# One exponential per head for a pair of tiles, and the gather's pieces one place later, in a graph attention kernel

**Profiler page.** The page is one execution under the profiler, slowest core; times in us unless marked ns, Lnnn a source line. Parts: engine busy times, 40 slices in busy tenths (PEclk is TensorE's granted clock), DMA queues, the critical chain, the costliest instruction groups (busy, mean ns, idle before and its releaser), DMA issues.

```text
span 1956.2 us, 29738 instructions
## 1 busy us (share of the span) xinstructions
PE 1722.1 (88%) x8978; PEld 781.7 (40%) x8978; DVE 1615.0 (83%) x1608; ACT 1505.9 (77%) x1547; POOL 373.3 (19%) x283
## 2 busy tenths in 40 slices
PE   4799999999999999999999999999999835699996
PEld 2233333333333333333333333333333224599896
DVE  3788888888888888888888888888888959576665
ACT  2688888888888888888888888888888823577665
POOL 2322222222222222222222222222222101000000
PEclk9799999999999999999999999999999966799998
DMA  3111111111111111111111111111111010687774
GB/s 135 65 43 43 43 43 53 51 47 44 43 43 43 43 43 43 43 46 53 51 43 43 43 43 43 43 43 43 43 54 54 9 45 0 246 271 267 238 268 129
DMA packets 44880, 145.88 MB, mean 75 GB/s; under 512 B 4892, under 2 KB 9884, under 8 KB 44700
## 3 DMA queue, kind: packets, MB, share of 16 engines
q1 hardware_dynamic: 44692, 143.30, 22.0%
q10 hardware_dynamic: 160, 2.23, 0.4%
HBM read 140.92 MB, written 4.59 MB: 74 GB/s over the span
## 4 chain that ended last, share of the span: by engine, by line
PE 66%; DVE 17%; issue 10%; ACT 2%; DVEq 2%; DMA 1%; POOL 1%; SPq 1%; ACTq 0%; POOLq 0%
PE ps L421 27%; PE ps L432 16%; DVE big L794 12%; PE ps L415 12%; PE ps L521 10%; ACT big L657 1%; DVEq L794 1%; DVE stat L948 1%; DVE big L1026 1%; PE ps L394 0%; ACT big L678 0%; DVE big L1046 0%; DMA big<-pick 0%; PE ps L403 0%; DVEq L792 0%
## 5 line engine op out<-in xcount | busy, mean ns | idle before, releaser
L794 DVE SCALAR_TENSOR_TENSOR big<-ps,low_d,fifth 128x1024 f32<-128x1024 f32 x1024 | 1256.3, 1278 | 176.2 <-PE ps L421 169.0
L575 ACT ACTIVATE big<-big,w_exp 128x1024 f32<-128x1024 f32 x1024 | 1154.8, 1146 | 242.3 <-DVE big L794 227.5
L421 PE MATMUL ps<-q_rows,pick_sb 128*128 (+1 forms) x2048 | 764.9, 465 | 96.0 <-DVE big L794 95.7
L421 PEld LDWEIGHTS ps<-q_rows,pick_sb 128*128 128x128 f32 x2048 | 321.9, 189 | 701.4 <-DVE big L794 578.3
L432 PE MATMUL ps<-big,h_tile 128*32 128x512 f32 x4096 | 546.5, 606 | 9.3 <-POOL h_tile L340 7.3
L329 POOL TENSOR_TENSOR fifth<-fifth,adj_in 128x1024 f32<-128x1024 f32 x130 | 309.7, 2383 | 708.7 <-DVE fifth L722 708.2
L521 PE MATMUL ps<-fifth,big 128*128 (+1 forms) x2048 | 236.7, 279 | 14.3 <-DVE big L1026 14.2
L415 PE MATMUL ps<-adj_in,id 128*128 128x512 f32 x512 | 247.1, 605 | 1.6 <-DVEq L776 1.6
L521 PEld LDWEIGHTS ps<-fifth,big 128*128 128x128 f32 x2048 | 235.4, 196 | 16.3 <-issue 15.3
L1026 DVE SCALAR_TENSOR_TENSOR big<-agg,big 128x1024 f32<-128x1024 f32 x128 | 153.8, 1223 | 81.0 <-ACT big L678 80.3
L678 ACT ACTIVATE big<-agg,stat 128x1024 f32<-128x1024 f32 x128 | 156.3, 1238 | 64.9 <-PE ps L521 64.6
(11 more groups left out here) (101 smaller groups left out, 269.6 us busy)
## 6 DMA issues: line engine op xcount, KB each, us to landing
adj_in<-adjT SPq DMA_DIRECT2D x130, 512.0 KB, 3.4
agg<-adjT SPq DMA_DIRECT2D x128, 512.0 KB, 4.6
big<-xT SPq DMA_DIRECT2D x4, 512.0 KB, 6.3
hid_dram<-agg ACTq DMA_DIRECT2D x1, 2048.0 KB, 8.5
out<-big SPq DMA_DIRECT2D x8, 256.0 KB, 4.5
big<-pick SPq DMA_DIRECT2D x1, 512.0 KB
rows_sb<-rows SPq DMA_DIRECT2D x1, 256.0 KB
fuse_sb<-fuse SPq DMA_DIRECT2D x1, 128.0 KB
```

The source lines that it names most:

```text
L421: last = nc.tensor.matmul(z_ps[:, q, b, :], pick_sb[:, h, :], q_rows[:, bass.ds(ib * IB + b * HALF, HALF)], start=False, stop=True, skip_g ...
L575: nc.scalar.activation(weights[:, q, h, :], weights[:, q, h, :], ACT.Exp, scale=w_exp[:, h:h + 1]).then_inc(weight_ready, 1)
L794: nc.vector.scalar_tensor_tensor(out=weights[:, q, h, :], in0=z_ps[:, q, :, :].rearrange("p b n -> p (b n)"), scalar=low_d[:, bass.ds((jt ...
```

**Timings so far.**

- time, median of 3: 1956.91 us (1956.42 to 1962.46)
- the profiled execution's own time: 1958.21 us
- span of its trace: 1956.2 us
- TensorE busy (matmul): 1722.1 us (88%)
- VectorE busy: 1615.0 us (83%)
- ScalarE busy: 1505.9 us (77%)
- GpSimd busy: 373.3 us (19%)
- chain that ended last: TensorE 66%, VectorE 17%, issue 10%, ScalarE 2%

**Reference program.**

```python
h = (x @ W.T).reshape(n, H, D)                      # H = 8 heads, D = 16
attn = a_src[:, None, :] + a_dst[None, :, :] + adj[:, :, None] * edge_W[:, 0] + edge_b
attn = jnp.where(adj[:, :, None] > 0, attn, -jnp.inf)
attn = softmax(leaky_relu(attn, 0.2), axis=1)
h_out = jnp.einsum('ijh,jhd->ihd', attn, h).reshape(n, H * D)
y = layernorm(h_out @ fuse_W.T + fuse_b)
x = layernorm(x + relu(y))
# second layer: softmax of adj * score over the edges, weights @ x, residual, layernorm
```

**Patch.** One exponential now takes both tiles of a head, 2048 columns, and signals once; it starts when the scores of both tiles are there. The gather waits for that signal. The pieces of heads 4 to 7 of the pair before stand at places 3, 4, 6 and 8 (before: 2, 4, 6, 8), those of heads 0 to 3 at 10, 12, 14 and 15 (before: 9, 11, 13, 15).

```diff
+LATE = {3: (0, 0), 4: (0, 1), 6: (1, 0), 8: (1, 1)}
+EARLY = {10: (0, 0), 12: (0, 1), 14: (1, 0), 15: (1, 1)}
...
             def gather(kp, q, g, b, start, stop):
                 if b == 0:
-                    pe.wait_ge(weight_ready, kp * SLOTS + 2 * (g * HG + HG - 1) + q + 1)
+                    pe.wait_ge(weight_ready, kp * H + g * HG + HG)
...
                     next_head(ib, q, h)
-                    if s == 2 and second:
+                    if s == 3 and second:
                         pe.wait_ge(agg_ready[1], ib * NH)
-                    if s in (2, 4, 6, 8) and (previous or not start):
-                        gather(kp - 1, (s - 2) // 4, 1, (s - 2) // 2 % 2, second, start)
-                    if s == 9 and start and previous:
+                    if s in LATE and (previous or not start):
+                        gather(kp - 1, LATE[s][0], 1, LATE[s][1], second, start)
+                    if s == 10 and start and previous:
                         pe.wait_ge(agg_ready[0], ib * NH)
-                    if s in (9, 11, 13, 15):
-                        gather(kp, (s - 9) // 4, 0, (s - 9) // 2 % 2, start, stop)
+                    if s in EARLY:
+                        gather(kp, EARLY[s][0], 0, EARLY[s][1], start, stop)
...
             def pair(ib, kp, r, previous=False):
-                for s in range(SLOTS):
-                    h, q = s // 2, s % 2
-                    act.wait_ge(score_ready, SC0 + kp * SLOTS + s + 1)
-                    nc.scalar.activation(weights[:, q, h, :], weights[:, q, h, :], ACT.Exp, scale=w_exp[:, h:h + 1]).then_inc(weight_ready, 1)
-                    if s == 2 and previous:
+                for h in range(H):
+                    act.wait_ge(score_ready, SC0 + kp * SLOTS + 2 * h + 2)
+                    nc.scalar.activation(weights[:, :, h, :], weights[:, :, h, :], ACT.Exp, scale=w_exp[:, h:h + 1]).then_inc(weight_ready, 1)
+                    if h == 1 and previous:
                         leave(ib - 1, 0)
-                    if s == 9 and previous:
+                    if h == 4 and previous:
                         leave(ib - 1, 1)
-                    if s in (10, 12):
-                        q = (s - 10) // 2
-                        both_signs(kp * 2 + 2 + q, (r + 2 + q) % AHEAD)
+                    if h in (5, 6):
+                        both_signs(kp * 2 + h - 3, (r + h - 3) % AHEAD)
```

**Outcome.** Change in run time: +2.6%.

The kernel with the change took 2008.67 us (median of 4, 2006.35 to 2011.0) beside 1957.38 us for the kernel before: a ratio of 1.0257 (95% interval 1.0235 to 1.0278), slower by 51 us. The span of the trace is 2004.6 us, 48.4 us more than before.

What follows compares the result with a forecast made beforehand. TensorE and VectorE, passing two score buffers, were taken to bound the kernel. About 0.8 us for the places plus 0.3 to 0.5 us of stall, 1.15 us over 64 pairs, made 74 us: 2030 us, range 1988 to 2046 us.

Steps and rivals of the forecast that it cites:

- What bounds the kernel there: Where the change acts, TensorE and VectorE pass two score buffers back and forth; ScalarE is off this path.
- The empty wait at place 3: Ahead of selection 3, TensorE's wait, formerly filled by the first late piece except 0.24 us, becomes 1.2 us idle.
- The price of the places: Gather pieces at their new places: selection 4 slips from 1024.50 to about 1025.0; about 0.8 us a pair is lost.
- The wait for the merged exponential: At the early piece at place 10, TensorE arrives before head 3 is ready: a stall of 0.3 to 0.5 us a pair.
- The sum: Over the whole kernel, 64 pairs at 1.15 us cost 74 us, giving 2030 us.
- The way to the other side: New places fill the waits of 0.46 us, half of TensorE's 96 us of waits goes: 1910 us; chance of faster 0.08.

**Why the prediction was right on the direction, and where its sizes were off.**

In a pair of tiles TensorE does selection matmuls at 16 places, 0 to 15 (selection 4 is that of place 4, score 4 what VectorE makes of it, and so on). Each selection fills one of two PSUM buffers, and has to wait until VectorE has done the score of two places before, which frees that buffer. Behind some of them stands a piece of the gather, about 1.0 us of work.

The main cause of the 51 us is one piece of the gather, moved from place 2 to place 3, so from in front of a selection for whose buffer TensorE has to wait anyway to behind it. Moved alone in the kernel before, it made it slower by 29 us (1988.07 against 1959.42 us); put back alone in the changed kernel, that took 1975.29 us, where the change as it is took 2008.67. The second cause is the merged exponential: with the places of the change but one exponential for each tile the kernel took 1986.16 us, so merging costs the remaining 20 to 25 us. The two costs don't add up from each part alone: merged, with all pieces at their old places, the exponential cost 67 us (2025.96 us).

- **What bounds the kernel there: right.** The prediction said that TensorE and VectorE set the pace together through two score buffers and that ScalarE does not. Merging took 130 us of work off ScalarE (1154.8 to 1025.2 us of exponentials), and the kernel became slower by 51 us. What counts is not how much work ScalarE has, but when a head's weights are ready: with all pieces at their old places TensorE waited 0.93 us a pair for the merged exponential.
- **The empty wait at place 3: right in mechanism.** The prediction said that the late piece had filled a wait that VectorE sets, and that one place later TensorE stands idle for 1.2 us. After the change it stands 1.22 us there, and the selection at place 3 still starts 6.32 us into each pair of tiles; before, with the piece in front of it, it started after 6.33 us. Before, seven of the eight pieces, each about 1.0 us, followed that point, now all eight do.
- **The price of the places: right up to place 4, over-sized behind it.** The prediction took about 0.8 us a pair for the new places. Measured with the new places alone, a pair went from 23.44 to 23.89 us, 0.45 us. The start was right: selection 4 was to slip by 0.5 us, and with only the first late piece moved it comes 0.46 us later (7.98 us into the pair, before 7.52). Of the 1.0 us of work that came behind place 3, about half was taken up by TensorE's wait of 0.46 us ahead of selection 4, which closed. The step that missed is the next one: the loss was to grow to 0.8 us by the end of the pair, and it did not grow. It is 0.45 us at selection 8 (13.08 against 12.63 us into the pair) and 0.45 us at the end. Why following both engines place by place gave 0.35 us too much stays open. Some of the durations were long: four scores in 4.86 us were counted as 1.215 us each, though within such a run one follows the other after (4.86 - 1.28) / 3 = 1.19 us, with 1.28 us for one alone, and a selection was counted as 0.73 us, though two in a row take 1.32 to 1.34 us where neither waits. It is not shown that these made the 0.35 us.
- **The early pieces' own move: no cost.** With only the first late piece moved the pair took 23.89 us, and with the early pieces moved from places 9, 11, 13, 15 to 10, 12, 14, 15 as well, 23.89 us again. With the merged exponential the same move is worth a lot: with the merged exponential and the pieces where they were, the kernel took 2025.96 us, and with the early ones moved 1975.29. At place 9 TensorE waited 0.93 us for the exponential, at place 10 it waits 0.19 to 0.20.
- **The wait for the merged exponential: right in mechanism, near in size by luck.** The prediction put 0.3 to 0.5 us on the early piece at place 10. Next to the same places with single exponentials that piece starts 0.29 us later (16.40 against 16.11 us into the pair), and the pair is 0.28 us longer (24.17 against 23.89): the delay comes through to the end whole. The prediction had it as the difference of two times, both counted from the end of score 7, the last score that the piece needs, and both too long. TensorE was to reach the piece after about 2.1 us; one score and one selection by the prediction's own durations make 1.95 us (1.215 + 0.73), and with single exponentials, where nothing held it up, TensorE started the piece 1.90 us after score 7 (1026.00 less 1024.10; the four scores from 1020.43 end at 1025.29, the last of them 1.19 us after score 7). The weights were to be ready after 2.3 us plus handoffs (the signals from engine to engine); with the merged exponential the piece started 2.17 us after score 7 (1038.25 less 1036.08, read the same way from the four scores of 1032.41). The two errors cancel almost wholly. The second has a plain source: the merged exponential was taken as twice 1.146, 2.3 us, and lasts 2.00 us. The Trainium skill, "ScalarE: Activation LUTs", section "What ACT_TABLE_LOAD costs", gives an activation with immediate scale and bias as 186 ns plus 0.833 ns a column and adds 93 ns for each operand given as a pointer to a 128 x 1 column; for this one, whose scale is such a column, that is an estimate of 1985 ns at 2048 columns and 1132 ns at 1024. The trace agrees, with 2002 and 1146 ns: the fixed part is paid once, not twice.
- **The sum: right in sign and range, high in size.** 64 pairs at 1.15 us were to make 74 us. A pair became longer by 0.73 us, 47 us in all, the two parts added (0.45 and 0.28); the prediction had 0.8 and 0.35 for them. Of the 51 us timed, 4 lie outside these 64 equal pairs or in the spread of the runs; that was not followed further.
- **The way to the other side: did not happen.** Half of the waits of TensorE for scores were to vanish at the new places. Its idle time ahead of the selections rose from 96.0 to 129.3 us. The wait of 0.46 us ahead of selection 4 did close, but the one ahead of selection 3 grew from 0.24 to 1.22 us.

**What to carry to other kernels.**

Where two engines pass buffers back and forth, put other work in front of the instruction whose time the partner engine sets, and compare how far into the period that instruction starts: here it was 6.3 us in all six kernels, so a piece in front of it was free and the same piece behind it cost 0.45 us each time round. Merging two instructions on an engine with slack saved a fixed cost here that was worth nothing, and held the first half's result back until both halves were done; price it by when the consumer can start, and move the consumer first (here 67 us of cost shrank to 16). Where waits followed decide a size, follow the kernel before in the same way too, and distrust a delay that grows further on in the period: here it stayed as it was at the first selection behind the moved piece.

**What was not expected of the hardware.**

ScalarE's exponential of 2048 columns takes 2002 ns against 1146 ns for 1024: the second 1024 columns cost 856 ns, so some 290 ns of each instruction (1146 less 856) don't depend on its width, if the duration is linear in the columns. The prediction had doubled the duration and so counted that part twice.
